# Expert weights asked for earlier, one third at a time

## The chip, the cores and the metric

The kernel runs on the 8 cores of one Trainium2 chip. Each core takes two of the sixteen sequences and runs the same program; no core waits for another. The metric is the time of the slowest core in microseconds (us). A core has five engines: TensorE (PE in the profile, its weight loads PEld), VectorE (DVE), ScalarE (ACT), GpSimd (POOL), and SyncE (SP), which here only issues DMAs.

## The reference, cut to what matters

A block of a transformer with the norm behind each part: attention with learned relative keys and values, layer norm, then one shared expert and eight routed ones of which each token uses two, layer norm. All is float32.

```python
qkv = x @ Wattn + battn                            # x: 16 sequences, 256 tokens, 128 channels
att = softmax(causal(q k^T / sqrt(8) + q . embk[t - s]))       # 16 heads of 8
y = att v + sum_s att[t, s] embv[t - s]
x = layernorm(x + y @ Wproj + bproj)
def expert(x, Wg, Wu, Wd): return silu(x @ Wg.T) * (x @ Wu.T) @ Wd.T   # 256 hidden units
out = expert(x, shared) + sum_e cw[..., e] * expert(x, Wg[e], Wu[e], Wd[e])
x = layernorm(x + out)
```

## The kernel before, in words

It is written engine by engine: each engine has a list of instructions in a fixed order, and counts in semaphores say what each waits for. Nothing reorders them. An engine that waits holds back all that is behind it in its list. On SP and POOL this holds for DMA issues too.

The work has four stages. **Attention of sequence 0** (in the profiled execution about 12 to 40 us of the span): `scores(0, o)` for 16 pairs of token groups, with maxima on DVE, exponentials on ACT, transposes (`turn`, line 747) and the product with the values (`content`, line 763). **Attention of sequence 1** (to about 66 us): the same, ahead of and between it on PE `relative(0, 2)` and `relative(0, 3)`, the product with the relative values (lines 783 and 787, 64 small matmuls each line and call). Its queries for the relative keys come as `q2rep1`, a 1 MB broadcast read from a scratch tensor that SP writes and reads back (`spill_q`, `spread_q`); DVE multiplies them by a mask in four pieces (`q_by_token`, line 1118), of which `scores(1, 0)` needs the first. SP's list up to that read is a chain: the spill of sequence 0's queries must land before `q2rep0` is issued, `q_by_channel` must land before `quads` is. **Relative values of sequence 1** and the way of its output through scratch memory (to about 83 us), beside the first units of the experts. **Experts** (to the end): for 2 x 9 experts, `up` makes gate and up values (lines 906 to 908), ACT takes the silu, DVE multiplies, ACT and POOL split the product in two float16 halves (`hidden_hi` on ACT, `low` on POOL, line 621), `down` multiplies by the down weights (lines 930 to 933). Inside this stage PE has `project_out(1)` (line 806), which needs what POOL's `normalise(.., 1)` makes (lines 448 and 451) out of the rows that came back from scratch memory.

The expert weights are float32 in memory and are used as the sum of two float16 halves. POOL loads them (`load_weights`, line 593) and splits them (`split_weights`: a cast on line 585, a subtraction on line 587). There are three blocks of 1152 KB (gates, ups, downs of all nine experts) and two places for them in `w32`. POOL asks for gates and ups when the other loads of the attention have landed (`k_spread_in`, `q2rep_in[1]`, `ev_in`), both at once. It splits once DVE has made all of q2 (`q2_done`). It asks for the downs when sequence 0's rows are back (`y2_back[0]`) and splits them once sequence 0 has its first layer norm (`x1_done`). PE waits for both halves of gates and ups ahead of the first `up`, and for the downs ahead of each `down`.

Of the kernel before, what the change touches and what calls it, by code (L numbers as in the profile page):

```python
# [24 lines left out]
P = 128  # L25
# [77 lines left out]
def attention_and_experts(nc, x, first, Wkv, xT1, bv, Wp, bp, ekrows, evrows, Wup, Wdn, WrT, rb,  # L103
# [25 lines left out]

    LAG, KEPT = 4, 10  # L130
# [7 lines left out]
    with ctx:  # L138
        def sem(name):
            return ctx.enter_context(nc.semaphore(name))  # L140

        def sb(name, shape, dt):
            return ctx.enter_context(nc.sbuf_tensor(name, shape, dt))
# [36 lines left out]
        w32 = sb("w32", [P, 2, E1 * I], F32)  # L180
# [100 lines left out]
        w32_in = [sem(f"w32_in{i}") for i in range(3)]  # L281
# [286 lines left out]
        def _(pool):  # L568
# [13 lines left out]
            def split_weights(i, hi, lo):  # L582

                pool.wait_ge(w32_in[i], 16)
                nc.gpsimd.tensor_copy(hi, w32[:, i % 2, :]).then_inc(w_hi_done, 1)
                pool.wait_ge(w_hi_done, i + 1)
                nc.gpsimd.tensor_tensor(lo, w32[:, i % 2, :], hi, ALU.subtract).then_inc(w_lo_done, 1)  # L587

            def load_weights(i, src):

                if i >= 2:
                    pool.wait_ge(w_lo_done, i - 1)
                pool.dma_start(w32[:, i % 2, :], src).then_inc(w32_in[i], 16)  # L593

            pool.wait_ge(k_spread_in, 4 * 16)
            pool.wait_ge(q2rep_in[1], 16)
            pool.wait_ge(ev_in, 16)
            for w in range(2):
                load_weights(w, Wup[:, w, :, :].rearrange("p e i -> p (e i)"))
# [3 lines left out]
            split_weights(0, wuph[:, 0, :, :].rearrange("p e i -> p (e i)"),  # L603
                          wupl[:, 0, :, :].rearrange("p e i -> p (e i)"))
            pool.wait_ge(router_in, 3 * 16)
            nc.gpsimd.tensor_copy(wrh[:, :], wr32[:, :]).then_inc(wr_done, 1)
            residual(1)
            pool.wait_ge(wr_done, 1)
            nc.gpsimd.tensor_tensor(wrl[:, :], wr32[:, :], wrh[:, :], ALU.subtract).then_inc(wr_done, 1)
            split_weights(1, wuph[:, 1, :, :].rearrange("p e i -> p (e i)"),  # L610
                          wupl[:, 1, :, :].rearrange("p e i -> p (e i)"))

            pool.wait_ge(y2_back[0], 4 * 16)
            load_weights(2, Wdn.rearrange("p e a c -> p (e a c)"))
            pool.wait_ge(x1_done, 2)
            split_weights(2, wdnh[:, :, :, :].rearrange("p e a c -> p (e a c)"),
                          wdnl[:, :, :, :].rearrange("p e a c -> p (e a c)"))
# [6 lines left out]
            for n in range(B * UNITS):  # L624
                low(n)
                if n == 2 * PROJECT_AT - 4:
                    normalise(nc.gpsimd, pool, 1)

        @block.tensor
        def _(pe):  # L630
# [257 lines left out]
            def up(c, u):  # L888
# [13 lines left out]
                xh, xl = xTh[:, c * TOK:c * TOK + TOK], xTl[:, c * TOK:c * TOK + TOK]  # L902
                for w in range(2):
                    b = GU[n % HELD][:, w * TOK:w * TOK + TOK]
                    wh, wl = (t[:, w, e, P * half:P * half + P] for t in (wuph, wupl))
                    nc.tensor.matmul(b, wh, xh, start=(w == 0), stop=False, skip_group_check=True)  # L906
                    nc.tensor.matmul(b, wh, xl, start=False, stop=False, skip_group_check=True)  # L907
                    end = nc.tensor.matmul(b, wl, xh, start=False, stop=True, skip_group_check=True)  # L908
                end.then_inc(up_ready, 1)

            def down(n):
# [9 lines left out]
                pe.wait_ge(w_lo_done, 3)  # L921
                e = n % E1
                for half in range(2):
# [14 lines left out]
            pe.wait_ge(w_lo_done, 2)  # L938
# [484 lines left out]
```

## Time and profile before

| | |
|---|---|
| median of 2 runs | 119.37 us (118.69 and 120.06) |
| the profiled execution's own time | 119.98 us |
| its span on the slowest core (core 2) | 118.4 us |
| spans of all cores | 112.9 to 118.4 us |
| PE, DVE, ACT, POOL busy | 85%, 70%, 57%, 43% |
| DMA traffic of a core | 11.90 MB, mean 101 GB/s |

A span is the time from a core's first to its last instruction. Idle time of an engine is put down to what ended it; "issue" means that the profile shows nothing it waited for. Core 2 is meant where no core is named. Times inside the span are us from its start.

### The profile page before, as it was taken

The numbers are of one execution on the slowest core, as the hardware profiler recorded it, in microseconds if no ns is written. First come the engines' busy times: TensorE is split into PE (matmuls) and PEld (weight loads), VectorE is DVE, ScalarE is ACT, GpSimd is POOL, SyncE is SP. The second block draws the span as 40 slices with busy tenths as digits, with TensorE's granted clock in tenths as the row PEclk, the third lists the DMA queues.
The fourth block names the chain that finished last, engine by engine and source line by source line (L and its number), as shares of the span: only waits on it lengthen the run. The fifth ranks groups of instructions, "written<-read, shape, count | busy, mean of one in ns | idle before, by whom it ended". The sixth has DMA issues, their size and how long they took to land.

```text
span 118.4 us, 4253 instructions; the slowest of 8 cores (112.9 to 118.4 us)
## 1 busy us (share of the span) xinstructions
PE 100.7 (85%) x1378; PEld 81.2 (69%) x1378; DVE 82.4 (70%) x236; ACT 67.0 (57%) x236; POOL 51.4 (43%) x59
## 2 busy tenths in 40 slices
PE   5869959895969956999998999999796999999920
PEld 5556647795946534767775667897794899999810
DVE  5157298979877702287775652797788879999962
ACT  4110237797965503379986522879435685866740
POOL 7100000000006039999610069987943755774800
PEclk9999999999999999999999999999999999999995
DMA  2731714359990899263328125654000000000101
GB/s 62 140 84 22 180 45 116 90 112 249 282 283 5 265 370 322 64 188 65 23 28 333 64 62 173 169 73 27 6 0 3 8 0 0 0 6 3 50 3 44
DMA packets 17766, 11.90 MB, mean 101 GB/s; under 512 B 11216, under 2 KB 16720, under 8 KB 17104
## 3 DMA queue, kind: packets, MB, share of 16 engines
q1 hardware_dynamic: 17312, 8.08, 28.8%
q0 software_dynamic: 432, 3.54, 8.6%
q8 instruction: 12, 0.20, 0.7%
q14 instruction: 10, 0.08, 0.3%
HBM read 8.76 MB, written 2.85 MB: 98 GB/s over the span
## 4 chain that ended last, share of the span: by engine, by line
PE 61%; DVE 12%; issue 10%; DMA 8%; SPq 2%; ACT 2%; POOL 1%; DVEq 1%; ACTq 0%; POOLq 0%
PE TB L747 8%; PE S L763 5%; DMA wkv<-in_Wkv 4%; PE S L724 4%; PE TB L783 3%; PE S L783 3%; PE S L713 3%; PE S L930 2%; DMA y2d<-z 2%; PE S L932 2%; PE S L933 2%; PE S L726 2%; DMA yT<-y2d 2%; PE TB L787 2%; PE TB L906 2%
## 5 line engine op out<-in xcount | busy, mean ns | idle before, releaser
L978 ACT ACTIVATE prob<-S,nmax 128x256 f32<-128x256 f32 (+15 forms) x64 | 23.4, 386 | 10.4 <-DVE nmax L1131 10.1
L621 POOL TENSOR_TENSOR quads<-qbd,quads 128x256 f16<-128x256 f32 x36 | 23.8, 672 | 11.0 <-ACT quads L1061 10.8
L1131 DVE TENSOR_REDUCE nmax<-S 128x2 f32<-128x512 f32 (+15 forms) x32 | 13.6, 434 | 10.0 <-PE S L729 10.0
L1061 ACT ACTIVATE quads<-qbd 128x256 f16<-128x256 f32 x36 | 14.9, 414 | 7.9 <-DVE qbd L1261 7.5
L747 PE MATMUL TB<-ident,prob 128*128 128x128 f32 x96 | 15.2, 281 | 1.4 <-ACT prob L978 1.2
L593 POOL DMA_DIRECT2D w<-in_Wup x2 | 1.2, 626 | 32.9 <-DMA evw<-in_evrows 32.9
L978 ACT ACTIVATION_READ_ACCUMULATOR prob<-S,nmax 128x1 f32 x64 | 13.9, 217 | 0.0
L930 PE MATMUL S<-wdnh,quads 128*128 128x128 f16 x64 | 11.6, 219 | 0.9 <-ACT quads L1061 0.8
L906 PE MATMUL TB<-xTh,wuph 128*128 128x256 f16 x44 | 12.0, 273 | 0.0
L908 PE MATMUL TB<-xTh,wupl 128*128 128x256 f16 x44 | 12.0, 273 | 0.0
L907 PE MATMUL TB<-xTl,wuph 128*128 128x256 f16 x44 | 12.0, 273 | 0.0
L747 PEld LDWEIGHTS TB<-ident,prob 128*128 128x128 f32 x96 | 10.1, 141 | 2.6 <-issue 2.5
L932 PE MATMUL S<-wdnl,quads 128*128 128x128 f16 x64 | 11.6, 219 | 0.0
L933 PE MATMUL S<-wdnh,quads 128*128 128x128 f16 x64 | 11.6, 219 | 0.0
L1055 ACT ACTIVATE qbd<-TB 128x256 f32<-128x256 f32 x22 | 8.2, 374 | 4.9 <-PE TB L908 4.4
L724 PE MATMUL S<-ekh,q 128*128 128x144 f16 (+8 forms) x64 | 10.1, 213 | 0.5 <-DVE q L1118 0.5
L1261 DVE TENSOR_TENSOR qbd<-qbd,TB 128x256 f32<-128x256 f32 x22 | 9.1, 411 | 1.6 <-ACT qbd L1055 1.4
L1276 DVE SCALAR_TENSOR_TENSOR qbd<-S,weight,qbd 128x128 f32<-128x128 f32 x32 | 9.6, 341 | 0.5 <-PE S L933 0.4
L726 PE MATMUL S<-ekl,q 128*128 128x144 f16 (+8 forms) x64 | 9.9, 211 | 0.0
L587 POOL TENSOR_TENSOR wupl<-w,wuph 128x2304 f16<-128x2304 f32 x2 | 9.3, 4632 | 0.3
L986 ACT ACTIVATE pt<-TB 128x512 f32<-128x512 f32 x13 | 7.9, 607 | 2.4 <-PE TB L747 2.4
L1139 DVE COPY pt<-TB 128x512 f32<-128x512 f32 x11 | 7.6, 688 | 0.7 <-PE TB L747 0.6
(154 smaller groups left out, 273.8 us busy)
## 6 DMA issues: line engine op xcount, KB each, us to landing
w<-in_Wup POOLq DMA_DIRECT2D x2, 1152.0 KB, 8.8
w<-in_Wdn POOLq DMA_DIRECT2D x1, 1152.0 KB, 5.5
q2rep<-qd SPq DMA_DIRECT2D x1, 1024.0 KB, 8.7
evw<-in_evrows SPq DMA_DIRECT2D x1, 1024.0 KB, 11.5
y1d<-z SPq DMA_DIRECT2D x2, 512.0 KB, 5.8
y2d<-z SPq DMA_DIRECT2D x8, 128.0 KB, 2.4
q2rep<-qd SPq DMA_DIRECT2D x1, 512.0 KB, 5.1
quads<-q_by_channel SPq DMA_DIRECT2D x4, 64.0 KB, 2.6
```

The costliest lines, as they stand in the source:

```text
L621: nc.gpsimd.tensor_tensor(hidl[n % KEPT][:, :], hid[n % HELD][:, :], hidh[n % KEPT][:, :], ALU.subtract).then_inc(lo_done, 1)
L724: nc.tensor.matmul(out_[:, s0:W2], qr, ekh[:, off + s0:off + W2], start=False, stop=False, skip_group_check=True)
L726: nc.tensor.matmul(out_[:, s0:W2], qr, ekl[:, off + s0:off + W2], start=False, stop=False, skip_group_check=True)
L747: last = nc.tensor.transpose(TB[i % 3][:, P * j:P * j + P], prob[:, at:at + P], ident[:, :])
L906: nc.tensor.matmul(b, wh, xh, start=(w == 0), stop=False, skip_group_check=True)
L907: nc.tensor.matmul(b, wh, xl, start=False, stop=False, skip_group_check=True)
L930: nc.tensor.matmul(o, hh, wdnh[:, e, half, :], start=(half == 0 and i == 0), stop=False, skip_group_check=True)
L932: nc.tensor.matmul(o, hh, wdnl[:, e, half, :], start=False, stop=False, skip_group_check=True)
L933: end = nc.tensor.matmul(o, hl, wdnh[:, e, half, :], start=False, stop=(half == 1), skip_group_check=True)
L978: last = nc.scalar.activation(prob[:, PB[g]:PB[g] + W2], bank(o, n)[:, 256 * a:256 * a + W2], ACT.Exp, bias=nmax[:, g:g + 1], accum_out=su ...
L1061: nc.scalar.activation(hidh[n % KEPT][:, :], hid[n % HELD][:, :], ACT.Copy).then_inc(hi_done, 1)
L1131: nc.vector.tensor_reduce(nmax[:, 2 * j:2 * j + 2], bank(o, n)[:, :].rearrange("p (a w) -> p a w", a=2)[:, :, 0:W2], AX.X, ALU.max, negate ...
```

## The change

Each of the three blocks is cut by experts in three pieces of 384 KB (experts 0 to 2, 3 to 5, 6 to 8). The gates and ups have six places in `w32` (which is as large as before), so none of the six waits for a place. POOL asks for the first when the transposed input of sequence 1 has landed (`xT_in[1]`, a load of the first microseconds), and for each further piece when the one before it has landed. Splitting starts at the same condition as before (`q2_done`), piece by piece, in the order gate 0, up 0, gate 1, up 1, gate 2, up 2. The three pieces of the downs are asked for behind the third, the fifth and the sixth split. Two of them are split where the whole block was (behind `x1_done`), the last one behind the second `low`. PE waits for the two pieces that an expert needs instead of for all.

```diff
-        w32 = sb("w32", [P, 2, E1 * I], F32)
+        w32 = sb("w32", [P, 2 * THIRDS, THIRD * I], F32)
...
+            def load_weights(i):
+
+                if i:
+                    pool.wait_ge(w32_in[i - 1], 16)
+                if i >= 2 * THIRDS:
+                    pool.wait_ge(w_lo_done, i - 2 * THIRDS + 1)
+                pool.dma_start(w32[:, i % (2 * THIRDS), :], weights(i, Wup, Wdn)).then_inc(w32_in[i], 16)
+
+            def split_weights(i):
+
+                hi, lo = weights(i, wuph, wdnh), weights(i, wupl, wdnl)
+                whole = w32[:, i % (2 * THIRDS), :]
                 pool.wait_ge(w32_in[i], 16)
-                nc.gpsimd.tensor_copy(hi, w32[:, i % 2, :]).then_inc(w_hi_done, 1)
+                nc.gpsimd.tensor_copy(hi, whole).then_inc(w_hi_done, 1)
                 pool.wait_ge(w_hi_done, i + 1)
-                nc.gpsimd.tensor_tensor(lo, w32[:, i % 2, :], hi, ALU.subtract).then_inc(w_lo_done, 1)
...
-            pool.wait_ge(k_spread_in, 4 * 16)
-            pool.wait_ge(q2rep_in[1], 16)
-            pool.wait_ge(ev_in, 16)
-            for w in range(2):
-                load_weights(w, Wup[:, w, :, :].rearrange("p e i -> p (e i)"))
+            pool.wait_ge(xT_in[1], 16)
+            for i in range(2 * THIRDS):
+                load_weights(i)
             pool.wait_ge(bp_in, 16)
             residual(0)
             pool.wait_ge(q2_done, 2 + len(PIECES))
...
+            for i in range(2 * THIRDS):
+                split_weights(i)
+                if i in (THIRDS - 1, 2 * THIRDS - 2):
+                    load_weights(2 * THIRDS + (i > THIRDS))
...
-            pool.wait_ge(y2_back[0], 4 * 16)
-            load_weights(2, Wdn.rearrange("p e a c -> p (e a c)"))
+            load_weights(3 * THIRDS - 1)
             pool.wait_ge(x1_done, 2)
...
+            split_weights(2 * THIRDS)
+            split_weights(2 * THIRDS + 1)
...
             for n in range(B * UNITS):
                 low(n)
+                if n == 1:
+                    split_weights(2 * THIRDS + 2)
...
+                if c == 0 and half == 0 and e % THIRD == 0:
+                    pe.wait_ge(w_lo_done, 2 * (e // THIRD + 1))
...
-                pe.wait_ge(w_lo_done, 3)
                 e = n % E1
+                pe.wait_ge(w_lo_done, 2 * THIRDS + e // THIRD + 1)
...
-            pe.wait_ge(w_lo_done, 2)
```

POOL's list, from its first load to the first splits, before (w is `w32`; CAST and TENSOR_TENSOR into wuph and wupl are the two steps of a split):

```order
L593 DMA w<-in_Wup 128x2304 [waits k_spread_in,q2rep_in1,ev_in]
L593 DMA w<-in_Wup 128x2304
L579 TENSOR_TENSOR xpb<-xb,bp_bc 128x256 [waits bp_in,xb_in0]
L585 CAST wuph<-w 128x2304 [waits q2_done,w32_in0]
L587 TENSOR_TENSOR wupl<-w,wuph 128x2304 [waits w_hi_done]
```

The same place now:

```order
L603 DMA w<-in_Wup 128x768 [waits xT1_in]
L603 DMA w<-in_Wup 128x768 [waits w32_in0]
L603 DMA w<-in_Wup 128x768 [waits w32_in1]
L603 DMA w<-in_Wup 128x768 [waits w32_in2]
L603 DMA w<-in_Wup 128x768 [waits w32_in3]
L603 DMA w<-in_Wup 128x768 [waits w32_in4]
L583 TENSOR_TENSOR xpb<-xb,bp_bc 128x256 [waits bp_in,xb_in0]
L610 CAST wuph<-w 128x768 [waits q2_done,w32_in0]
L612 TENSOR_TENSOR wupl<-w,wuph 128x768 [waits w_hi_done]
```

The first load hangs on one early landing alone, and each of the other five on the piece before it; the splits hang on what they did.

POOL's list, around the down weights and sequence 1's way back, before (quads are the low halves, yT_1 the two steps of `normalise`):

```order
L593 DMA w<-in_Wdn 128x2304 [waits y2_back0,w_lo_done]
L585 CAST wdnh<-w 128x2304 [waits x1_done,w32_in2]
L587 TENSOR_TENSOR wdnl<-w,wdnh 128x2304 [waits w_hi_done]
L621 TENSOR_TENSOR quads<-qbd,quads 128x256 [waits hidh_done] x7
L448 TENSOR_TENSOR yT_1<-yT_1 128x256 [waits y1_back1,y2_back1]
L451 TENSOR_TENSOR yT_1<-yT_1,rden 128x2x16x8 [waits ysum_by_gpsimd]
```

The same place now:

```order
L603 DMA w<-in_Wdn 128x768 [waits w32_in7,w_lo_done]
L610 CAST wdnh<-w 128x768 [waits x1_done,w32_in6]
L612 TENSOR_TENSOR wdnl<-w,wdnh 128x768 [waits w_hi_done]
L610 CAST wdnh<-w 128x768 [waits w32_in7]
L612 TENSOR_TENSOR wdnl<-w,wdnh 128x768 [waits w_hi_done]
L637 TENSOR_TENSOR quads<-qbd,quads 128x256 [waits hidh_done] x2
L610 CAST wdnh<-w 128x768 [waits w32_in8]
L612 TENSOR_TENSOR wdnl<-w,wdnh 128x768 [waits w_hi_done]
L637 TENSOR_TENSOR quads<-qbd,quads 128x256 [waits hidh_done] x5
L452 TENSOR_TENSOR yT_1<-yT_1 128x256 [waits y1_back1,y2_back1]
L455 TENSOR_TENSOR yT_1<-yT_1,rden 128x2x16x8 [waits ysum_by_gpsimd]
```

The last third of the down weights is now split between the second and the third low half, with five low halves and `normalise` behind it.

## Rows read from the trace of the kernel before

**Rows 1.** Cores: span, mean granted TensorE clock.

```profile
core 0: 116.9 us, clock 0.977
core 2: 118.4 us, clock 0.989
```

**Rows 2.** Timeline of PE, core 2: start, us, operation, idle before it.

```profile
45.53 0.41 PE L787 MATMUL TB<-pt,evw 128*32 128x64 f32 x5 [2.36 <-issue]
```

**Rows 3.** Waits of PE in core 0 (two rows), then core 4: total, times, longest.

```profile
PE TB L787 <- issue: 2.9, 1, 2.9
PE S L763 <- issue: 0.6, 1, 0.6
...
PE TB L787 <- issue: 1.0, 1, 1.0
```

**Rows 4.** Windows of core 2: busy us of each engine, clock, DMA share, GB/s.

```profile
8.00:24.00 16.00, 14.15 (x126) 10.86 (x125) 12.25 (x26) 6.99 (x27) 0.00 (x0) 1.00 0.34 84
24.00:34.00 10.00, 8.53 (x135) 7.72 (x133) 8.99 (x21) 8.21 (x40) 0.00 (x0) 1.00 0.88 243
34.00:40.00 6.00, 5.26 (x83) 3.13 (x83) 4.32 (x8) 4.59 (x19) 1.99 (x3) 1.00 0.42 94
40.00:45.50 5.50, 3.17 (x64) 2.12 (x61) 0.69 (x1) 0.27 (x1) 2.10 (x1) 1.00 1.00 363
66.50:73.00 6.50, 6.50 (x135) 4.44 (x131) 2.75 (x12) 1.68 (x4) 3.73 (x2) 1.00 0.35 105
```

**Rows 5.** DMA queues: packets, MB, share; whole span, then 43 to 44.3 us.

```profile
q8 instruction: 12, 0.20, 0.7%
...
q8 instruction: 1, 0.02, 4.5%
```

**Rows 6.** Timeline of POOL, core 2.

```profile
36.30 1.25 POOL L593 DMA_DIRECT2D w<-in_Wup  x2 [32.89 <-DMA evw<-in_evrows]
...
43.32 2.10 POOL L585 CAST wuph<-w 128x2304 f16<-128x2304 f32 x1 [5.02 <-DMA w<-in_Wup]
...
69.12 2.10 POOL L585 CAST wdnh<-w 128x2304 f16<-128x2304 f32 x1 [7.71 <-DVE qbd L99]
71.36 4.63 POOL L587 TENSOR_TENSOR wdnl<-w,wdnh 128x2304 f16<-128x2304 f32 x1 [0.15 <-POOL wdnh L585]
75.95 1.97 POOL L621 TENSOR_TENSOR quads<-qbd,quads 128x256 f16<-128x256 f32 x3
...
81.79 0.73 POOL L448 TENSOR_TENSOR yT<-yT 128x256 f32<-128x256 f32 x1 [0.33 <-DMA yT<-y2d]
```

**Rows 7.** DMA issues of the page: KB each, us from issue to landing.

```profile
w<-in_Wup POOLq DMA_DIRECT2D x2, 1152.0 KB, 8.8
w<-in_Wdn POOLq DMA_DIRECT2D x1, 1152.0 KB, 5.5
q2rep<-qd SPq DMA_DIRECT2D x1, 1024.0 KB, 8.7
...
out<-qbd SPq DMA_DIRECT2D x2, 128.0 KB, 1.8
...
xTb<-in_xT SPq DMA_DIRECT2D x1, 128.0 KB, 4.0
```

**Rows 8.** Timeline of SP's issues, core 2.

```profile
3.40 0.44 SPq L527 DMA_DIRECT2D xTb<-in_xT  x1
...
23.52 0.56 SPq L469 DMA_DIRECT2D q2rep<-qd  x1
```

**Rows 9.** Timeline of DVE, core 2: the mask product at pair 15.

```profile
33.86 0.68 DVE L1118 TENSOR_TENSOR q<-q2rep,masks 128x1024 f16<-128x1024 f16 x1
```

**Rows 10.** Waits, core 2: PE for the mask product.

```profile
PE S L724 <- DVE q L1118: 0.5, 1, 0.5
```

**Rows 11.** Timeline of ACT, core 2: the second high half of the experts.

```profile
75.70 0.41 ACT L1061 ACTIVATE quads<-qbd 128x256 f16<-128x256 f32 x1
```

**Rows 12.** Timeline of PE, core 2: the projection of sequence 1.

```profile
83.52 0.68 PE L806 MATMUL XB<-wp,yT 128*128 128x128 f32 x4 [0.96 <-POOL yT L451]
```

More of the change, by code:

```diff
@@ L128, in attention_and_experts @@
     RANK = 5
+    THIRDS = 3
+    THIRD = E1 // THIRDS
     LAG, KEPT = 4, 10
@@ L280, in attention_and_experts @@
         wp_in = sem("wp_in")
-        w32_in = [sem(f"w32_in{i}") for i in range(3)]
+        w32_in = [sem(f"w32_in{i}") for i in range(3 * THIRDS)]
         router_in = sem("router_in")
@@ L580, in residual, with third_of, weights @@
                                         bp_bc[:, :].unsqueeze(1).broadcast_to([P, 2, C]), ALU.add).then_inc(xpb_done, 1)
-            def split_weights(i, hi, lo):
+            def third_of(w, i):
+                mine = w[:, THIRD * i:THIRD * i + THIRD]
+                return mine.rearrange("p e c -> p (e c)") if len(w.shape) == 3 else mine.rearrange("p e a c -> p (e a c)")
+            def weights(i, gates_and_ups, downs):
+                if i < 2 * THIRDS:
+                    return third_of(gates_and_ups[:, i % 2, :, :], i // 2)
+                return third_of(downs, i - 2 * THIRDS)
+            def load_weights(i):
[7 more added lines that the diff above has]
+                whole = w32[:, i % (2 * THIRDS), :]
                 pool.wait_ge(w32_in[i], 16)
-                nc.gpsimd.tensor_copy(hi, w32[:, i % 2, :]).then_inc(w_hi_done, 1)
+                nc.gpsimd.tensor_copy(hi, whole).then_inc(w_hi_done, 1)
                 pool.wait_ge(w_hi_done, i + 1)
-                nc.gpsimd.tensor_tensor(lo, w32[:, i % 2, :], hi, ALU.subtract).then_inc(w_lo_done, 1)
[L589 to L593, printed above, removed]
-            pool.wait_ge(k_spread_in, 4 * 16)
-            pool.wait_ge(q2rep_in[1], 16)
-            pool.wait_ge(ev_in, 16)
-            for w in range(2):
-                load_weights(w, Wup[:, w, :, :].rearrange("p e i -> p (e i)"))
+                nc.gpsimd.tensor_tensor(lo, whole, hi, ALU.subtract).then_inc(w_lo_done, 1)
+            pool.wait_ge(xT_in[1], 16)
+            for i in range(2 * THIRDS):
+                load_weights(i)
             pool.wait_ge(bp_in, 16)
@@ L602, in _ @@
             pool.wait_ge(q2_done, 2 + len(PIECES))
[L603 to L611, printed above, removed]
-            pool.wait_ge(y2_back[0], 4 * 16)
-            load_weights(2, Wdn.rearrange("p e a c -> p (e a c)"))
+            for i in range(2 * THIRDS):
+                split_weights(i)
+                if i in (THIRDS - 1, 2 * THIRDS - 2):
+                    load_weights(2 * THIRDS + (i > THIRDS))
+                if i == 2 * THIRDS - 2:
+                    pool.wait_ge(router_in, 3 * 16)
+                    nc.gpsimd.tensor_copy(wrh[:, :], wr32[:, :]).then_inc(wr_done, 1)
+                    residual(1)
+                    pool.wait_ge(wr_done, 1)
+                    nc.gpsimd.tensor_tensor(wrl[:, :], wr32[:, :], wrh[:, :], ALU.subtract).then_inc(wr_done, 1)
+            load_weights(3 * THIRDS - 1)
             pool.wait_ge(x1_done, 2)
-            split_weights(2, wdnh[:, :, :, :].rearrange("p e a c -> p (e a c)"),
-                          wdnl[:, :, :, :].rearrange("p e a c -> p (e a c)"))
+            split_weights(2 * THIRDS)
+            split_weights(2 * THIRDS + 1)
             def low(n):
```

## The prediction, made before the changed kernel ran

> **What bounds the kernel now.** I read the cores first, because the time is that of the slowest: core 2 spans 118.4 us, core 0 116.9 [rows 1]. Then the windows, to see which engine is full where. In 66.5 to 73 us PE is busy for all of 6.50 us; in 40 to 45.5 for only 3.17 of 5.50, while DMA is at a share of 1.00 [rows 4]. Both stretches run the same code, the relative values of one sequence and of the other. The timeline has the hole of the first: PE stands still for 2.36 us ahead of a matmul on line 787, and what ended it is "issue" [rows 2]. That is no semaphore. The other cores have it at the same line, 2.9 us in core 0, 1.0 in core 4 [rows 3].
>
> What is it? Program code comes by DMA too: queue q8 moved 12 packets, 0.20 MB in all, so some 17 KB each, and one of them falls into 43 to 44.3 us, inside the hole [rows 5]. I read the hole as PE out of instructions, with its next block of code late because the DMA engines are full. They are full of the gates and ups: POOL asks for both at 36.30 us, and the cast at 43.32 started as the first landed [rows 6]. In the second pass DMA is at 0.35 and there is no hole [rows 4]. That the weights cause the lateness is an inference from this pair; no row shows the code block waiting for them.
>
> POOL itself bounds nothing in the first half: it sits idle for 32.89 us, and PE's first `up` comes behind the relative values of sequence 1, which keep it full to 73 us [rows 4]. POOL's order matters at one place, 75 to 83 us. PE waited 0.96 us at the projection of sequence 1 for POOL's `normalise` [rows 12], which itself started 0.33 us after a low half, as its data landed [rows 6]. Behind that projection come the layer norm on DVE, and PE is full from there on; what is late there ends late.
>
> **The first six loads leave 36 to 48 us.** The first is asked for as xTb lands, at 3.40 + 4.0 = 7.4 us [rows 7, 8]. A piece has 384 KB. With little beside them 128 KB took 1.8 us and 1152 KB 5.5 [rows 7]; on the line through both, 384 KB take 1.8 + 256 x 3.7 / 1024 = 2.7 us. Six in a row end at 7.4 + 16.3 = 23.7 us at best. With company I take 4 us each (the pair before took 8.8 us in the median for three times the bytes): 31.4 us. Either is ahead of 40 us, so PE's block of code at the hole meets nearly idle engines, as the second pass did. **Gain: 2.36 us in core 2**, 2.9 in core 0. Bounds: 0 (the block is late for another reason) to 2.36 plus nothing more in core 2; in core 0 the 0.6 us hole of line 763 [rows 3] could go as well, so up to 3.5 there. I take 2.2 in core 2, nearly all, since the second pass shows none.
>
> **What the six meet instead.** Their bytes, 2.36 MB at the 363 GB/s of the full stretch, are 6.5 us of all engines. From 8 to 24 us the engines are idle for 0.66 x 16 = 10.6 us [rows 4], so most of it fits. From 24 to 34 us the share is 0.88 already: q2rep1, asked for at 23.52 us, lands at 32.2 [rows 7, 8], and DVE uses it at 33.86 [rows 9], a slack of 1.6 us. By the 4 us estimate one to two pieces fall into this stretch, each with 0.39 MB / 363 = 1.1 us of engine time; SP's chain of small spills ahead of it may lose 0 to 1 us too. So q2rep1 lands 1.1 to 3.2 us later: cost 0 to 1.6 us. Its first piece is followed on DVE by others for which PE waited 0.5 us already [rows 10], so there is little to absorb what is over. The same delay may reach the block of code that comes just ahead of line 763, 0 to 1 us; both push the same PE instructions, so they don't add up. I take **0.3 us** for the two together: the low end fits core 2, cores with an earlier start may pay up to the 1.6.
>
> A page speaks against cutting the loads. The Trainium skill ("DMA: Bandwidth & Descriptors", Bandwidth) advises at least 1 MiB per DMA, as each has a fixed cost of about 2 us; by its fit a piece would take 0.9 + 2.0 = 2.9 us. The rows' 2.7 us agree with that. By that rule the cut makes the loads last 17 us, but nothing waits for them, so the sum stays.
>
> Costs of nothing: six issues of some 0.6 us on POOL instead of two, inside 32.89 us of idleness, behind which only the residual waits, needed at 83 us. POOL waits for each landing, and SP's queue isn't behind it. Splitting starts when q2 is done, so no later than the 43.32 us of now, and the nine pieces' casts and subtractions are as long together as the three were; the down pieces are loaded between these splits, one at a time, 1.1 us of engine time each, and are used from 69.12 on. PE's added waits are met long before.
>
> **The last third of the downs.** Before, POOL started the low halves at 75.95, 0.66 us each, and had done seven before 81.79 [rows 6]. Now two thirds of the split end at 69.12 + 2/3 x (2.10 + 0.15 + 4.63) = 73.7. The second low half needs ACT's second high half, done at 76.11 [rows 11], so it ends at 76.8. Then comes the last third: 2.3 us, to 79.1. Five low halves of 0.66: 82.4. `normalise` then starts at 82.5 instead of 81.79, **0.7 us later**, and PE's wait of 0.96 at the projection grows by as much. Bounds: 0 (high halves later than I read, DMA later than before) to 0.9. DVE and PE also wait for single low halves; the third now ends at 79.8, about when its users come, which is why I don't take less.
>
> **Sum**, on core 2: -2.2 + 0.3 + 0.7 = -1.2 us. Against the profiled execution's own 119.98 us that is 118.8. That execution was slow for this kernel, 0.6 over the median of 119.37 (118.69 and 120.06); against the median the sum is 118.2. I say **118.4 us**. What a measurement can tell from no change is about 2%, here 117.0 and 121.8.
>
> **Rivals.**
>
> A, *the gain without the costs*. Pieces land by 24 us, POOL's third is hidden by a later DMA, and core 0's second hole goes too: -2.4 to -3.5, so 116 to 117. For it: 10.6 us of idle DMA ahead of 24 us. Against it: the order of POOL's list, which is certain. Chance 0.17.
>
> B, *the hole moves*. The code block just ahead of line 763 comes in 24 to 34 us, where DMA is at 0.88 already, and core 0 has 0.6 us of hole there. With weights in that stretch it grows to 2 us or more, and 2.2 gained is 2 lost: -2.2 + 2 + 0.7 = +0.5, so 119.9 on the median. Chance 0.17.
>
> C, *the loads last too long, or the hole isn't theirs*. If each of the six took 5.5 us, as the whole block of the downs, they would end at 40.4 and still be there; if the code is late by itself, nothing goes either: +0.7, so 120.1. For it: PE consumes this code faster than any other. Against it: the second pass. Here belongs a page of the Trainium skill ("Runtime: NRT & Kernel Launch", Instruction fetch mechanics), which says that code comes in 16 KiB blocks ahead of need and that this is mostly hidden. By that rule the 2.36 us were something else and the change gains nothing; the 17 KB packets agree with the block, the hole of up to 2.9 us at a dense place doesn't with the hiding. Chance 0.13.
>
> D, *slower: q2rep1 is starved*. SP's chain (spill, land, read back) is made of small DMAs in just the stretch into which the pieces go. If two of them wait for a piece's 1.1 us each and three pieces fall beside q2rep1, it lands 2.2 + 3.3 = 5.5 us later, 3.9 over the slack: -2.2 + 3.9 + 0.7 = +2.4, so 121.8. It decides from a landing later than 33.9 us in core 2 on; over 36 it eats the whole gain. Against it: one piece at a time, and 10.6 idle us ahead. Chance 0.12.
>
> **How the numbers follow.** The forecast itself has 0.41. Its own spread is 117.0 to 119.5. Faster by over 2%: all of A but 0.02, and 0.07 of the forecast where both costs are small, 0.22. Slower by over 2%: half of D, plus 0.04 for something not seen, 0.10. Within: 0.68. The range reaches down into A (116.7) and up over B and C to the edge of D (121.0); about 0.08 is left out below and 0.1 above.
>
> **What would show it.** Right: no "issue" hole over 0.5 us at the relative-values line of sequence 0 on any core; w issues from 7.4 us on, the sixth landed by 32; windows with 8 to 24 us at a DMA share near 0.6. q2rep1 landing between 33 and 35.5 with DVE idle for it under 1 us. POOL's list: third split between the low halves, PE's wait ahead of the projection 1.5 to 1.8 us. Wrong: the hole still there with idle DMA engines; an issue hole of 1.5 us or more at line 763's code; DVE idle for q2rep for 2 us; or the projection's wait unchanged because the data from scratch memory came later.

## The result, and the profile after

The changed kernel takes 122.71 us in the median of 11 runs (120.65 to 126.47); the kernel before, run beside it on the same chip, 119.87 (118.69 to 120.88, 10 runs). The ratio of their times is 1.0149 with a 95% interval of 1.008 to 1.0218: slower, by about 1.8 us. In some executions of any kernel the cores of one half of the chip run at a lower clock and end later; the ratios leave those out, so they can differ from the ratio of the medians, and where too few others are left none is given. The forecast of 118.4 us and its range of 116.7 to 121.0 both miss.

The cores come first. Each core's span and mean granted clock; the row of core 0 before is in [rows 1].

```profile
core 0: 120.8 us, clock 0.957
core 1: 114.6 us, clock 0.994
core 2: 117.6 us, clock 0.957
core 7: 120.4 us, clock 0.949
```

Core 1, where DVE waits only 0.2 us for the transfer that follows, spans 114.6. The slowest are 6 us behind it, and their clock is down. The page shows where, in its clock line of 40 slices of 3 us:

```profile
PEclk9986999999985599999999999999999999999999
```

The 12th to 14th slices (8, 5, 5) are 33 to 42 us: just ahead of and inside the relative values of sequence 0. The waits of core 0 (engine, line, what it waited for: total, times, longest) name what PE stood for there:

```profile
POOL w L603 <- DMA w<-in_Wup: 29.9, 5, 8.3
PE S L742 <- DVE q L1137: 4.4, 2, 3.8
DVE q L1137 <- DMA q2rep<-qd: 4.1, 1, 4.1
```

This is a new chain: the broadcast of q2 from scratch memory lands late, DVE's mask product waits 4.1 us for it, and PE 3.8 us for DVE (before: neither waits here on any core). No wait for "issue" is left at the relative values, on any core; that was the hole of [rows 2, 3]. The page's chain that ended last now has this transfer as its largest DMA part:

```profile
DMA q2rep<-qd 10%; PE TB L765 6%; DMA q_by_channel<-qs 5%; PE S L781 5%; DMA wkv<-in_Wkv 4%; POOL quads L637 4%; PE S L801 3%; PE TB L801 3%; PE S L742 3%; SPq L484 3%; PE S L731 3%; ACT quads L1080 2%; DVE qbd L1280 2%; PE S L744 2%; PE S L805 2%
```

Its second DMA, `q_by_channel`, tells why the broadcast was late in being asked for. SP's issues in core 0 after, and then before:

```profile
14.70 0.40 SPq L478 DMA_DIRECT2D q_by_channel<-qs  x1
21.02 1.76 SPq L484 DMA_DIRECT2D quads<-q_by_channel  x4
24.92 0.56 SPq L473 DMA_DIRECT2D q2rep<-qd  x1
```

```profile
13.32 0.40 SPq L474 DMA_DIRECT2D q_by_channel<-qs  x1
17.81 1.76 SPq L480 DMA_DIRECT2D quads<-q_by_channel  x4
21.57 0.56 SPq L469 DMA_DIRECT2D q2rep<-qd  x1
```

SP stands at its spreads until the spill of 128 KB (`q_by_channel`) has landed, and q2rep of sequence 1 is behind them in its queue. What these transfers took is on the page after (KB each, us from issue to landing):

```profile
w<-in_Wup POOLq DMA_DIRECT2D x6, 384.0 KB, 5.9
q2rep<-qd SPq DMA_DIRECT2D x1, 1024.0 KB, 11.8
q_by_channel<-qs SPq DMA_DIRECT2D x1, 128.0 KB, 6.2
```

and in core 0 before:

```profile
q2rep<-qd SPq DMA_DIRECT2D x1, 1024.0 KB, 8.3
q_by_channel<-qs SPq DMA_DIRECT2D x1, 128.0 KB, 4.4
```

So the landing moved from 21.57 + 8.3 = 29.9 to 24.92 + 11.8 = 36.7 us, by 6.8: 1.7 because this core reached its first scores later in this execution (11.2 against 9.5 us), 1.8 by the landing of the spill, 3.5 by the transfer itself, less 0.2 elsewhere. Core 0 had a long spill before, too: over the eight cores it took 2.9 us in the mean (1.9 to 4.4) before and 5.3 (3.3 to 6.5) after.

The six loads, in POOL's timeline of core 0, did not end by 32 us; the last landed at 46.3:

```profile
7.97 0.71 POOL L603 DMA_DIRECT2D w<-in_Wup  x1 [4.58 <-DMA xTb<-in_xT]
13.38 0.54 POOL L603 DMA_DIRECT2D w<-in_Wup  x1 [4.69 <-DMA w<-in_Wup]
20.20 0.54 POOL L603 DMA_DIRECT2D w<-in_Wup  x1 [6.28 <-DMA w<-in_Wup]
24.60 0.54 POOL L603 DMA_DIRECT2D w<-in_Wup  x1 [3.87 <-DMA w<-in_Wup]
33.48 0.54 POOL L603 DMA_DIRECT2D w<-in_Wup  x1 [8.35 <-DMA w<-in_Wup]
40.76 0.54 POOL L603 DMA_DIRECT2D w<-in_Wup  x1 [6.74 <-DMA w<-in_Wup]
```

**Where the time went.** From each core's trace I took the starts of four pieces of work: the first scores of sequence 1, its own start being free of all this; the relative values of sequence 0 (their first matmul and the last one on line 783, now 801); the first `up`; the projection of sequence 1. Means over the 8 cores, in us:

| stretch | before | after | difference |
|---|---|---|---|
| start to first scores of sequence 1 | 31.9 | 31.7 | -0.2 |
| to the start of the relative values of sequence 0 | 5.6 | 9.2 | +3.6 |
| the relative values of sequence 0 | 8.1 | 5.9 | -2.3 |
| to the first `up` | 24.3 | 24.3 | 0 |
| to the projection of sequence 1 | 11.1 | 12.1 | +1.0 |
| to the end | 34.4 | 34.8 | +0.4 |

They add up to +2.5, as the mean span does, 115.4 to 117.9 us. The gain of the hole, 0.8 to 3.8 us a core, is there in full. It is more than paid for ahead of it.

The +3.6 can be split further, by what PE did from the first scores of sequence 1 to the relative values (means over the cores, in us):

| in this stretch | before | after | difference |
|---|---|---|---|
| PE idle for DVE's mask product (q2rep) | 0 | 1.8 | +1.8 |
| PE idle for "issue", ahead of `content` | 0.3 | 0.4 | +0.1 |
| the rest, PE at work | 5.4 | 7.0 | +1.6 |

The rest is the same work. It took 5.4 and 5.5 us in cores 1 and 4, whose granted clock was 1.00 in 34 to 40 us, and 6.9 to 8.3 in the six others, where it was 0.51 to 0.78. So nearly half of this loss is clock, not waiting.

The clock fell once more, on cores 3, 5 and 7: 0.79 in 80 to 88 us, 1.00 on the others. There PE's wait at the projection was 1.9, 2.0 and 2.5 us, on the others 1.6. These three make the +0.4 of the last row (35.1 to 35.6 us against 34.4 or 34.5) and 0.3 of the +1.0 above it.

### The profile page after: what moved, and what is told of

It is laid out like the page before. It is cut to its first block, busy times and chain, and to the rows that moved or that the text cites. A ratio compares the mean times of both kernels' runs of the same rounds, so it can differ in the third digit from the quotient of the medians.

```text
span 120.8 us, 4292 instructions; the slowest of 8 cores (114.6 to 120.8 us)
## 1 busy us (share of the span) xinstructions
PE 100.4 (83%) x1378; PEld 81.3 (67%) x1378; DVE 83.7 (69%) x236; ACT 67.1 (56%) x236; POOL 56.4 (47%) x77
## 3 DMA queue, kind: packets, MB, share of 16 engines
q0 software_dynamic: 720, 3.54, 10.9%
## 4 chain that ended last, share of the span: by engine, by line
PE 46%; DMA 19%; DVE 10%; issue 9%; POOL 5%; SPq 4%; ACT 3%; DVEq 1%; POOLq 1%; ACTq 0%
DMA q2rep<-qd 10%; PE TB L765 6%; DMA q_by_channel<-qs 5%; PE S L781 5%; DMA wkv<-in_Wkv 4%; POOL quads L637 4%; PE S L801 3%; PE TB L801 3%; PE S L742 3%; SPq L484 3%; PE S L731 3%; ACT quads L1080 2%; DVE qbd L1280 2%; PE S L744 2%; PE S L805 2%
## 5 line engine op out<-in xcount | busy, mean ns | idle before, releaser
L997 ACT ACTIVATE prob<-S,nmax 128x256 f32<-128x256 f32 (+15 forms) x64 | 23.4, 386 | 10.4 <-DVE nmax L1150 10.2
L637 POOL TENSOR_TENSOR quads<-qbd,quads 128x256 f16<-128x256 f32 x36 | 23.7, 672 | 11.4 <-ACT quads L1080 11.2
L603 POOL DMA_DIRECT2D w<-in_Wup x6 | 3.4, 566 | 34.5 <-DMA w<-in_Wup 29.9
L765 PE MATMUL TB<-ident,prob 128*128 128x128 f32 x96 | 15.7, 287 | 1.8 <-ACT prob L997 1.6
L950 PE MATMUL S<-wdnh,quads 128*128 128x128 f16 x64 | 11.6, 219 | 0.9 <-ACT quads L1080 0.8
L952 PE MATMUL S<-wdnl,quads 128*128 128x128 f16 x64 | 11.6, 219 | 0.0
L953 PE MATMUL S<-wdnh,quads 128*128 128x128 f16 x64 | 11.6, 219 | 0.0
L612 POOL TENSOR_TENSOR wupl<-w,wuph 128x768 f16<-128x768 f32 x6 | 10.0, 1666 | 0.9
L742 PEld LDWEIGHTS S<-ekh,q 128*128 128x128 f16 x64 | 5.7, 99 | 6.8 <-issue 5.9
## 6 DMA issues: line engine op xcount, KB each, us to landing
q2rep<-qd SPq DMA_DIRECT2D x1, 1024.0 KB, 11.8
```

The source lines that it names most:

```text
L637: nc.gpsimd.tensor_tensor(hidl[n % KEPT][:, :], hid[n % HELD][:, :], hidh[n % KEPT][:, :], ALU.subtract).then_inc(lo_done, 1)
L742: nc.tensor.matmul(out_[:, s0:W2], qr, ekh[:, off + s0:off + W2], start=False, stop=False, skip_group_check=True)
L765: last = nc.tensor.transpose(TB[i % 3][:, P * j:P * j + P], prob[:, at:at + P], ident[:, :])
L950: nc.tensor.matmul(o, hh, wdnh[:, e, half, :], start=(half == 0 and i == 0), stop=False, skip_group_check=True)
L952: nc.tensor.matmul(o, hh, wdnl[:, e, half, :], start=False, stop=False, skip_group_check=True)
L997: last = nc.scalar.activation(prob[:, PB[g]:PB[g] + W2], bank(o, n)[:, 256 * a:256 * a + W2], ACT.Exp, bias=nmax[:, g:g + 1], accum_out=su ...
```

## The experiments

Differences are to the changed kernel unless the kernel before is named. The "relative values" are always those of sequence 0; undisturbed they last 5.8 to 5.9 us.

### Whose hole it was: loads_behind_relative

The kernel before, its two loads only once the relative values are done.

```diff
             pool.wait_ge(ev_in, 16)
+            pool.wait_ge(y_ready, len(Y_ORDER))
             for w in range(2):
```

> The kernel before with one wait more: gates and ups (two whole blocks) are asked for once PE is through with the relative values of sequence 0. Theory 1 (the full DMA engines make the hole of 1.0 to 2.9 us by delaying PE's code): no issue hole over 0.5 us at line 787 on any core, and the time falls to 117 to 118 us, if the splits still end before PE needs them. Rival 3 (the code is late at this dense place by itself): the hole stays at 1 us or more, and the time stays at 119.9 or grows by what PE waits for the splits.

127.09 us (4 runs; the kernel before beside it 119.84), ratio 1.0611 (1.0554 to 1.0669). Windows of core 2, 40 to 45.5 us (busy us of PE, PEld, DVE, ACT, POOL, clock, DMA share, GB/s):

```profile
40.00:45.50 5.50, 5.50 (x131) 4.12 (x119) 0.89 (x2) 2.03 (x5) 0.00 (x0) 1.00 0.43 125
```

The same stretch had PE at 3.17 and DMA at 1.00 in [rows 4]. Relative values 5.8 to 5.9 us on all eight cores, no issue hole in them. So the hole is caused by the weights' traffic, which the prediction had only inferred. (A hole at another place, ahead of `content`, stays with no weights in flight: 0.3 to 1.1 us on four cores.) The time is worse for another reason, seen in core 3, DVE and then PE:

```profile
62.22 2.10 DVE L448 TENSOR_TENSOR yT<-yT 128x256 f32<-128x256 f32 x1 [1.39 <-DMA yT<-y2d]
64.42 4.58 DVE L451 TENSOR_TENSOR yT<-yT,rden 128x256 f32<-128x256 f32 x1
```

```profile
69.15 1.19 PE L807 MATMUL XB<-wp,yT 128*128 128x128 f32 x4 [6.39 <-DVE yT L451]
```

Line 448 takes 0.42 us in core 2 before. Here POOL's cast (61.94, 2.10 us) and subtraction (64.19, 4.54 us) of the second block run at that moment, and DVE's two operations end as they end. The splits may not meet `normalise` or the layer norm of sequence 0.

### One block in flight: blocks_in_turn

The kernel before, the second block asked for when the first has landed.

```diff
             for w in range(2):
+                if w:
+                    pool.wait_ge(w32_in[0], 16)
                 load_weights(w, Wup[:, w, :, :].rearrange("p e i -> p (e i)"))
```

> The kernel before with one wait more: the second block of 1152 KB is asked for when the first has landed. It tells whether the hole needs both blocks in flight or one. If one is enough: relative values of sequence 0 still take 7 to 9 us on the late cores, and the time stays at 119.9. If it is the depth of the queue: 6 to 6.5 us, and 118 us.

120.27 us (10 runs; before 119.67), ratio 0.9952 (0.9879 to 1.0026): no change. The relative values still last 6.1 to 8.3 us; in core 2 PE's row reads

```profile
42.95 0.41 PE L789 MATMUL TB<-pt,evw 128*32 128x64 f32 x5 [2.10 <-issue]
```

One block of 1152 KB in flight is enough to keep the code waiting.

### Thirds at the old start: thirds_old_start

```diff
-            pool.wait_ge(xT_in[1], 16)
+            pool.wait_ge(k_spread_in, 4 * 16)
+            pool.wait_ge(q2rep_in[1], 16)
+            pool.wait_ge(ev_in, 16)
             for i in range(2 * THIRDS):
```

> The changed kernel with one thing undone: POOL asks for the first third when the attention's loads have landed, as the kernel before did; thirds, one at a time, and the third split between the low halves stay. Theory 1 (the early traffic delays q2rep1, DVE and PE stand still for it, PE's clock falls): the wait of the mask product for q2rep1 is gone on all cores, PE's clock stays at 1.00 from 34 to 46 us, and the time falls to 119 to 120.5 us; of the hole at the relative values some of the 1 to 2.9 us stays, since a piece is there when PE's code is fetched, and PE's wait at the projection stays at 1.6. Rival 1 (the cutting itself or the waits on PE cost): the time stays at 122 to 123.

131.27 us (4 runs; before 119.84), ratio 1.0979 (1.0897 to 1.106). No theory had that. Two of its results bear on the question: DVE's wait for q2rep is gone and the clock is 1.00 in 34 to 40 us on all cores, so the early start alone causes both; and the relative values last 5.8 to 5.9 us, so one piece in flight leaves no hole there even from the old start. The loss comes later. Core 3 asks for its sixth piece at 57.51 us, and the splits stand behind them in POOL's program, until they meet the layer norm. DVE's rows in core 3, and PE's behind them:

```profile
65.01 0.17 DVE L74 TENSOR_SCALAR ln_work<-ln_work 128x2 int32<-128x2 int32 x1
65.28 1.49 DVE L77 TENSOR_TENSOR ln_work<-ln_work 128x2 f32<-128x2 f32 x1
66.87 1.24 DVE L79 TENSOR_TENSOR ln_work<-ln_work 128x2 f32<-128x2 f32 x1
...
70.61 0.15 DVE L89 TENSOR_SCALAR ln_work<-ln_work 128x2 f32<-128x2 f32 x1
70.86 1.60 DVE L91 SCALAR_TENSOR_TENSOR ln_work<-ln_work 128x2 f32<-128x2 f32 x1
```

```profile
75.24 0.66 PE L833 MATMUL XB<-ident,qbd 128*128 128x128 f32 x2 [7.68 <-DVE qbd L99]
```

Operations of two elements take 1.2 to 1.6 us where they take 0.16 undisturbed.

### Three pieces early: three_early

```diff
             for i in range(2 * THIRDS):
+                if i == THIRDS:
+                    pool.wait_ge(k_spread_in, 4 * 16)
+                    pool.wait_ge(q2rep_in[1], 16)
+                    pool.wait_ge(ev_in, 16)
                 load_weights(i)
```

> The changed kernel with three pieces early and three behind the attention's loads (evw landed). Theory 1: the three land by some 20 to 25 us, q2rep1 is late only by what SP's chain of spills loses, 1 us or less, DVE waits for it under 1 us in most cores, and the hole is 0.5 to 2 us on the cores where the other three meet PE's code: 120 to 121 us. Rival 2 (what delays q2rep1 is mainly the spills ahead of it, not the sharing beside it): q2rep1 is issued as late as in the changed kernel (about 24.9 us on a late core), DVE still waits 2 to 4 us, 122 us.

122.9 us (4 runs; before 119.84), ratio 1.0237 (1.0121 to 1.0352). With hardly a piece beside q2rep it lands 8.2 us after its issue in the mean (before 8.7, after 9.7). But it is issued 14.0 us after the core's first scores (before 11.3, after 13.4), and DVE waits up to 3.1 us for it. So of the two ways in which pieces can make it late, the one by SP's small transfers is the larger. The clock fell here too, to 0.53 to 0.55 in 34 to 40 us on cores 2, 3, 5 and 7. On core 3 PE didn't wait for q2rep at all; it had an issue hole of 0.9 us, and the rest of its stretch took 8.4 us instead of 5.4.

### Pieces behind the spills: behind_spills

```diff
-            pool.wait_ge(xT_in[1], 16)
+            pool.wait_ge(k_quad_spill, 16)
+            pool.wait_ge(q_spill[1], 32)
             for i in range(2 * THIRDS):
```

> The changed kernel with its first load behind SP's last small spills (queries and keys of sequence 1), some 10 us later. It parts the two ways in which q2rep1 is late. If the spills ahead of it are the main loss (rival 2): q2rep1 is issued 11.3 us after the first scores as before (13.4 in the changed kernel), lands at most 1.5 us later than before, and DVE waits 0 to 1 us for it. If the sharing beside it is: it lands 2 us or more later, DVE waits 1 to 3 us. The splits start later (the sixth piece lands near 45 us) and may run into DVE's norm of sequence 0 on some cores; the time is 120 to 122 us either way.

The complement. 125.7 us (4 runs; before 119.67), ratio 1.0382 (1.0279 to 1.0485). The issue is back at 11.1 us after the first scores, `q_by_channel` took 2.7 us in core 0, the landing 10.2 us in the mean; DVE waits for 0 to 1.1 us. That agrees with the split of the lateness in the changed kernel, +2.1 us of 3.1 from the chain of spills and +1.0 from sharing, in kind: with the spills spared, the issue is as early as before and what is left, 1.5 us of a longer transfer, is sharing. But cores 0, 2 and 4 lost as much in the stretch up to the relative values as in the changed kernel (9.3 to 9.5 us, before 5.2 to 6.3). PE's waits for q2rep were only 0.7, 0 and 0.7 us there, its issue holes 0.3 to 0.8; the clock was 0.50 to 0.55 in 34 to 40 us. Core 6, with an issue hole of 1.4 us, stayed at 1.00. So a fall of the clock doesn't need a long wait for q2rep, and what else brings it on is open. The time is worse since the loads end late and the splits meet the layer norm again; core 0, PE's waits:

```profile
PE XB L832 <- DVE qbd L99: 2.2, 2, 1.9
PE XB L825 <- POOL yT L455: 1.6, 1, 1.6
```

### What the clock adds: kept_warm

36 matmuls on constants ahead of PE's wait for the late scores, so that PE is busy while it has nothing to do.

```diff
                 if n and o == 0:
+                    for _ in range(36):
+                        nc.tensor.matmul(XB[:, 0:P], warm[:, :], warm[:, :], start=True, stop=True)
                 by_token_wait(n, o)
```

> The changed kernel with 36 matmuls on a zeroed tile (their result is never read) on PE just ahead of its wait for the mask product of q2rep1. They take 1.9 us at full clock, inside the wait where it is longer. Theory (a good part of the loss is PE's clock, which falls after the wait): granted clock 1.00 from 34 to 46 us on cores whose wait was 2 us or more, and these cores end 1 to 2 us earlier than in the changed kernel, 121 to 121.5 us. If the clock matters little: 122.7 us or, with the matmuls on cores without a wait, more.

123.41 us (4 runs; before 119.67), ratio 1.0314 (1.0204 to 1.0423): it gains nothing as a kernel. As a measurement it gives one pair. Window 34 to 40 us of core 7, kept warm and then changed kernel (engines as above, then clock, DMA share):

```profile
34.00:40.00 6.00, 5.03 (x80) 3.80 (x84) 3.49 (x7) 1.95 (x8) 0.54 (x1) 1.00 0.81 258
```

```profile
34.00:40.00 6.00, 5.29 (x50) 3.64 (x54) 3.05 (x6) 2.07 (x8) 0.82 (x2) 0.51 0.72 223
```

DVE's wait for q2rep was 4.5 us in the first and 3.8 in the second, so the data were no earlier; the granted clock was 1.00 against 0.51. The stretch from the first scores to the relative values lasted 9.4 us warm and 10.9 cold; in core 0, with waits of 3.7 and 4.1, 8.9 and 11.0. With the waits' differences counted (0.7 longer warm in core 7, 0.4 shorter in core 0) the low clock cost 2.2 and 1.7 us. By PE's own idle time (1.9 and 1.5 us warm, 3.5 and 3.8 cold) and 1.9 us for the added matmuls it is 1.8 in both. Other cores of this kernel had q2rep later still, core 3 with a wait of 6.1 us on DVE, and that is where the gain went; whether the added matmuls' own code, for which PE stood 1.2 to 1.8 us on four cores, had a part in that is open.

### The last third: downs_whole and paced_late_third

`downs_whole` splits the last third of the downs with the others, ahead of the low halves.

```diff
             split_weights(2 * THIRDS + 1)
+            split_weights(2 * THIRDS + 2)
...
                 low(n)
-                if n == 1:
-                    split_weights(2 * THIRDS + 2)
```

> The changed kernel with the last third of the downs split ahead of all low halves, where the block was split before. Theory 1: PE's wait at the projection goes from 1.6 us back to 1.0, and the time falls by 0.7 us of the changed kernel's, to about 122. Rival 1: the wait stays at 1.6, as it has another cause (data of the way back later), and nothing changes.

122.34 us (6 runs; before 119.84), no ratio. In its profile PE's wait at the projection was 1.0 to 2.8 us, below 1.3 on two cores only, so it decides nothing. Therefore the same edit was made later on a kernel without the trouble in the first half (`paced`, below): the downs loaded in one, split in three, the last third between the low halves again.

```diff
             split_weights(2 * THIRDS)
+            split_weights(2 * THIRDS + 1)
...
                 low(n)
+                if n == 1:
+                    split_weights(2 * THIRDS + 2)
```

> The paced version with the down weights loaded in one but split in three, the last third between the second and third low half, PE waiting third by third, as in the changed kernel. Theory 1, the late third is what lengthened the stretch up to the projection of sequence 1 (the prediction's +0.7): first up to projection 11.8 to 12.1 us on quiet cores instead of 10.8 to 11.6, PE's wait there for POOL's yT 1.6 us instead of about 1.0, 0.4 to 0.8 us slower than the paced version sent with it. Theory 2, the stretch was longer because the data of sequence 1 came back later: wait and stretch as in the paced version, time the same within 0.2 us.

On the page of each core the wait is now the same; this is core 0, and its POOL:

```profile
PE XB L828 <- POOL yT L455: 1.6, 1, 1.6
```

```profile
71.03 0.89 POOL L610 CAST wdnh<-w 128x768 f16<-128x768 f32 x1
72.06 1.64 POOL L612 TENSOR_TENSOR wdnl<-w,wdnh 128x768 f16<-128x768 f32 x1
73.66 3.25 POOL L641 TENSOR_TENSOR quads<-qbd,quads 128x256 f16<-128x256 f32 x5
76.87 0.71 POOL L452 TENSOR_TENSOR yT<-yT 128x256 f32<-128x256 f32 x1
```

No idle time stands ahead of line 452: POOL's own list sets it. With the downs split in one piece, line 452 has 0.62 us of idleness ahead of it and waits for the data from scratch memory. First `up` to projection is 11.8 to 11.9 us on all eight cores, against 10.9 to 11.6 (mean 11.3). So Theory 1 holds for the mechanism: the third costs 0.2 to 0.9 us a core, 0.5 in the mean. The kernel's time doesn't show it: 118.54 us, ratio 0.9791 (0.9736 to 0.9846), beside 117.83 and 0.9807 for `paced_again`.

### Versions that keep the gain: two_in_flight, paced, paced_sooner, paced_again

`two_in_flight` has the pieces at the old start, but asks for two, and for the next behind each split; downs whole.

```diff
-            pool.wait_ge(xT_in[1], 16)
-            for i in range(2 * THIRDS):
+            pool.wait_ge(k_spread_in, 4 * 16)
+            pool.wait_ge(q2rep_in[1], 16)
+            pool.wait_ge(ev_in, 16)
+            for i in range(2):
                 load_weights(i)
...
                 split_weights(i)
...
+                if i + 2 < 2 * THIRDS:
+                    load_weights(i + 2)
...
+            pool.wait_ge(y2_back[0], 4 * 16)
+            load_weights(2 * THIRDS)
```

> Gates and ups in six thirds, but asked for when the attention's loads have landed, two at a time, each further one behind a split; the downs as one block, loaded and split where the kernel before does it. Theory 1 (early traffic is the loss, full engines beside PE's code are the hole): scores of sequence 0 and q2rep1 as in the kernel before; relative values of sequence 0 take 6 to 7 us on every core instead of 6.7 to 9.7; PE's wait at the projection is 1.0; 117.5 to 118.5 us, faster than before by 1 to 2%. Rival (pieces are worse than blocks wherever they stand): 120 us or more.

119.13 us (10 runs; before 119.67), ratio 0.9915 (0.9868 to 0.9961). Relative values 5.8 to 7.0 us, with an issue hole of 0.7 us in core 7 and 0.2 in core 5. The clock was 0.72 and 0.78 in 34 to 40 us on cores 3 and 4, with no wait for q2rep and issue holes of 0.9 and 0.6 us ahead of `content`; that cost 1.5 us each. In core 0 two splits waited 3.0 us together for their piece; in core 4 the down weights' subtraction met DVE's ranking, where one operation (line 1308) took 3.37 us instead of the 0.4 of its neighbours.

`paced`, as a change to that, asks for the third piece when the first has landed, then three ahead, and for the downs right behind the last split.

```diff
+            pool.wait_ge(w32_in[0], 16)
+            load_weights(2)
...
-                if i + 2 < 2 * THIRDS:
-                    load_weights(i + 2)
+                if i + 3 < 2 * THIRDS:
+                    load_weights(i + 3)
+            pool.wait_ge(y2_back[0], 4 * 16)
+            load_weights(2 * THIRDS)
...
-            pool.wait_ge(y2_back[0], 4 * 16)
-            load_weights(2 * THIRDS)
```

> Gates and ups in thirds from the old start on (evw landed), two in flight: the third one as the first lands, the others behind a split each, so that no split waits for its piece as two did by 1.5 us each with two in flight and no third ahead. The downs are asked for right behind the last split. Theory: relative values of sequence 0 near 5.9 us on all cores; splits end by 54 to 58 us and leave DVE's norm of sequence 0 alone; PE's wait at the projection of sequence 1 goes back to 1.0 to 1.2 us; 117.5 to 118.5 us, 1.2 to 1.8% faster than the kernel before. Rival: the third cut of the splits costs as much as the hole, 119 us as with two in flight.

116.98 us (6 runs; before 119.89), ratio 0.9801 (0.9719 to 0.9884). Core 0, its window and its POOL:

```profile
40.00:45.50 5.50, 5.50 (x124) 4.18 (x117) 1.06 (x2) 2.04 (x5) 5.20 (x5) 1.00 0.87 232
```

```profile
34.40 1.27 POOL L601 DMA_DIRECT2D w<-in_Wup  x2 [31.00 <-DMA evw<-in_evrows]
38.69 0.54 POOL L601 DMA_DIRECT2D w<-in_Wup  x1 [3.02 <-DMA w<-in_Wup]
...
55.47 1.64 POOL L615 TENSOR_TENSOR wupl<-w,wuph 128x768 f16<-128x768 f32 x1
```

PE is full over the place of the old hole, with the weights coming in beside it, and the last gate and up split ends at 57.1 us, ahead of `normalise` and layer norm.

`paced_sooner` is `paced` without the wait for evw:

```diff
-            pool.wait_ge(ev_in, 16)
```

> The same, with the first load when q2rep1 has landed and evw is still under way (some 3 us sooner). Theory: the small spills and q2rep1 are the only things that must not meet weights; evw has slack to PE's relative values, so nothing is lost and some time is gained for the splits on late cores: equal to the paced kernel or 0.3 us faster. Rival: evw or PE's code just ahead of line 763 is late (issue hole of over 1 us there), 0.5 to 1.5 us slower.

117.59 us (6 runs), ratio 0.9853 (0.9761 to 0.9946): no different from `paced`. Relative values 5.9 us on all eight cores.

> The paced version once more, as the one to compare the next kernel with and to see whether its gain repeats. If it does: ratio to before 0.975 to 0.99, relative values of sequence 0 at 5.9 us on all cores, first up to projection of sequence 1 10.8 to 11.6 us on quiet cores. If the first reading was luck of the starts: ratio 0.99 to 1.0.

117.83 us (6 runs; before 119.88), ratio 0.9807 (0.9761 to 0.9852): the gain repeats, 1.9% against the kernel before, and by the two ratios, 0.9807 / 1.0149, 3.4% against the change. This is `paced` unchanged. Its relative values were not 5.9 us on all cores, as expected, but 5.9 to 6.7, with issue holes of 0.4 us at the old place in cores 0 and 4 and 0.2 in core 2.

## Why the prediction was wrong

**What bounds the kernel.** Right. The hole was the weights' doing (`loads_behind_relative`), and with the change it went on all cores. Rival C, that it wasn't theirs, falls. On the rule that it cited (the Trainium skill, "Runtime: NRT & Kernel Launch", Instruction fetch mechanics: fetches are mostly hidden), the relative values agree when no weights are in flight, and disagree by up to 2.9 us a time when a block of 1152 KB is [rows 3].

**The gain of 2.2.** Right in size: 2.3 in the mean, 2.8 in core 2.

**The length of the loads.** Wrong, 5.9 us a piece in the median of core 0 and 4.8 over all cores (3.4 to 11.3), against the 4 taken and the bound of 2.7; the sixth was asked for at 40.76 us in core 0, not landed by 32. The 2.9 us, an estimate by the fit of the Trainium skill ("DMA: Bandwidth & Descriptors", Anatomy of one DMA — SWDGE (gpsimd) path), is further off. Both that and the line through two rows leave out the company, and my 4 gave the company too little. Late as they were, the pieces did PE's code no harm at the relative values. But this put pieces beside everything that SP asks for, from 8 us on.

**The 0.3 for q2rep1. This is the step that failed.** The prediction had the right chain, small transfers of SP first, then sharing, and bounded the lateness at 1.1 to 3.2 us less the slack of 1.6. Measured, the lateness is 3.1 in the mean (2.1 by the issue, 1.0 by the transfer): at the top of the bounds, not at their low end. DVE's wait was 0 to 4.1 us, PE's 0 to 3.8, 1.8 in the mean. And the wait was only half of it: the granted clock fell, which was in no term, and the same work took 1.6 us more in the mean. The stretch as a whole grew by 3.6 us where the sum had 0.3. The sum also saw a wait that wasn't there: the 0.5 us of [rows 10] is PE's wait for a mask product of sequence 0, long before q2rep1 lands, as the timeline of core 2 before has it:

```profile
22.77 0.18 PE L724 MATMUL S<-ekh,q 128*128 128x32 f16 x1 [0.51 <-DVE q L1118]
```

I took the low end because core 2 had slack; but the time is that of the slowest of eight cores, and the latest sets it. The prediction read an idle share of 0.66 in 8 to 24 us as room. Room for bytes it was: the share there rose from 0.34 to 0.57 over the cores to 0.57 to 0.77. For a chain of transfers that each wait for the one ahead, latency counts, and `q_by_channel` went from 2.9 to 5.3 us in the mean.

**The 0.7 for the last third.** Right in mechanism and about in size: 1.0 against 1.6 us of wait at the projection in most cores, +1.0 in the stretch with three later cores in it, and 0.5 measured alone. What those three lost to the clock behind it was in no term either.

**Costs of nothing.** One was not nothing: a third's cast takes 0.82 us and its subtraction 1.65 to 1.71, and with the gaps three of them last from 44.34 to 52.1 in core 0, 7.8 us, where a block took 2.10 + 0.15 + 4.63 = 6.9 [rows 6]. It was covered here, as POOL had slack. That POOL's program stands behind its last load was called harmless; in `thirds_old_start` and `behind_spills` this is what costs the most.

**The rivals.** D was the case, with a chance of 0.12. Its +2.4 us stands near what was measured (+1.8 by the ratio, +2.5 by the mean span), but by luck: it had q2rep1 5.5 us later, which is too much, and no fall of the clock. Its own point of decision, a landing later than 33.9 us in core 2, can't be read off directly, as this core began its first scores 2.8 us earlier than before and had the landing at 33.3; counted from its first scores, the landing was 3.9 us later than before. In core 0 it was at 36.7. B appeared in small: ahead of the content scores (line 781) PE had issue holes of 0.3 to 1.3 us on four cores, before 0.6 to 0.9 on three. A had no part.

## What to carry to other kernels

Idle DMA engines are room for bytes only: before moving a large load into them, list the chains of small dependent transfers in that stretch, and give each the lateness of the busy stretch rather than of the idle one. Where TensorE's clock falls, the loss is larger than the wait: behind waits of 3.4 to 3.8 us it was some 2 us more here, and in some cores of `behind_spills` 3 us with no wait or hole of over 1 us ahead of it. What removed the hole, or all but 1.0 us of it, was smaller pieces, a few in flight, each asked for as the one before is used; starting earlier wasn't needed.

## What the runs showed of the hardware

- The granted clock was 0.51 to 0.61 in 34 to 40 us (part of it at the lower of its two levels, 1.2 of 2.4 GHz) on five cores of the changed kernel, where PE had waited 1.2 to 3.8 us for DVE. It was 0.78 on core 5, with no such wait and an issue hole of 0.9 us. It stayed at 1.00 on core 1, with an issue hole of 1.3, and on core 4, with a wait of 1.4 and a hole of 0.5. In `behind_spills` and `three_early` it was 0.50 to 0.55 on some cores with less than 1 us of either. The length of the wait doesn't sort them. With 36 matmuls added, cores 0 and 7 stayed at 1.00, though PE still stood for 1.5 and 1.9 us in all; core 3, where it stood another 3.6 us behind them, fell to 0.90.
- VectorE beside GpSimd's casts and subtractions: 2-element operations with two inputs 1.2 to 1.6 us instead of 0.16, the 128x256 ones 2.1 and 4.6 instead of 0.42. Those with one input weren't spared: on two elements they took 0.15 to 0.69 in that stretch of core 3 and up to 1.53 in `behind_spills` (line 72), and the 128x128 one of line 99 took 2.26. The Trainium skill ("SBUF — State Buffer", SBUF: two separate sides) has the two engines share a pair of ports as an exclusive lock, held for the whole instruction, which a VectorE operation with two SBUF inputs needs. The rows with two inputs agree with it; what held those with one is open.
- Code fetch and weights: holes with a 1152 KB block in flight (DMA share 0.86 to 1.00), none with one piece of 384 KB in flight (four runs, all cores), and with two or three in flight none on most cores, even at a share of 0.87 and 232 GB/s, and 0.2 to 1.0 us on the others (the 1.0 on core 1 of `paced_late_third`, DMA share 0.80). Whether the size of a transfer, its number in flight or the bytes a second decide was not separated.
- Open too is which of `paced`'s two differences from `two_in_flight` brought the last 1%: the third piece in flight or the earlier downs.
